# Splitting the value product of a two-pass cross attention into two steps and reordering a block

### What does this kernel compute?

```python
q = _fq_sym(q * scale); k = _fq_sym(k); v = _fq_sym(v, axis=2)
attn = softmax(einsum('bhqd,bhkd->bhqk', q, k))     # over 12000 keys
attn = _fq_unsigned(attn, axis=-1)                  # round(attn / (max / 255)) * (max / 255)
out = einsum('bhqk,bhkd->bhqd', attn, v) @ Wp + bp
```

### What was edited?

The function `product` becomes two. `total_product` holds the four float32 sums and waits for the exponentials alone; `value_product` holds the value products, waits for the rounded tiles and signals `pv`. In a block each of the two sums now stands between two fills of score banks, and the first value product stands behind the third of the four scores, where it stood ahead of it before. All else, the six slots and their waits among it, stays.

```diff
-ORDER = (("score", 0), ("score", 1), ("pair", 0), ("product", 0), ("one", 0), ("pair", 2), ("score", 2), ("score", 3),
-         ("mixed", 0), ("product", 1), ("one", 1))
+ORDER = (("score", 0), ("one", 0), ("total", 0), ("pair", 0), ("score", 1), ("score", 2), ("mixed", 0), ("total", 1),
+         ("pair", 2), ("value", 0), ("score", 3), ("value", 1), ("one", 1))
...
-                def product(b):
+                def total_product(b):
                     pair, at = divmod(b, KT // 2)
-                    pe.wait_ge(s["rounded"], 2 * b + 2)
+                    pe.wait_ge(s["exp"], 2 * b + 2)
                     if at == 0 and pair > 0:
                         pe.wait_ge(s["pv_sb"], pair)
                     for g in range(4):
...
+                def value_product(b):
+
+                    pair, at = divmod(b, KT // 2)
+                    pe.wait_ge(s["rounded"], 2 * b + 2)
                     for g in range(4):
...
-                        elif what == "product" and n // 2 + i >= PRODUCT_LAG:
-                            product(n // 2 + i - PRODUCT_LAG)
+                        elif what == "total" and n // 2 + i >= PRODUCT_LAG:
+                            total_product(n // 2 + i - PRODUCT_LAG)
+                        elif what == "value" and n // 2 + i >= PRODUCT_LAG:
+                            value_product(n // 2 + i - PRODUCT_LAG)
```

More of the change, by code:

```diff
@@ L482, in steps @@
     for what, i in ORDER:
-        if what in ("pair", "one", "mixed") and scoring or what in ("score", "product") and again:
+        if what in ("pair", "one", "mixed") and scoring or what in ("score", "total", "value") and again:
             yield what, i
@@ L1045, in _ @@
                 for b in range(PAIRS * KT // 2 - PRODUCT_LAG, PAIRS * KT // 2):
-                    product(b)
+                    total_product(b)
+                    value_product(b)
                 fold_groups(PAIRS - 1)
```

### Where does the old version spend its time?

One profiled execution on the slowest core, in us unless ns is written; L12 is line 12 of the kernel. 1 busy time (PEld: TensorE's weight loads), 2 busy tenths in 40 slices (PEclk: granted clock), 3 DMA queues, 4 the chain that ended last, 5 costly groups with the idle time before them and its releaser, 6 DMA issues. The chain is left out here.

```text
span 1937.3 us, 40808 instructions
## 1 busy us (share of the span) xinstructions
PE 1805.5 (93%) x16285; PEld 949.8 (49%) x16285; DVE 1345.0 (69%) x2345; ACT 1116.3 (58%) x1665; POOL 967.1 (50%) x1021
## 2 busy tenths in 40 slices
PE   7989999989999999999999999999999898888898
PEld 3476888856665333333333333333333356666554
DVE  1353777775667998999999999999910255677622
ACT  2170566645623776777777677777777446565311
POOL 1010455559811887878788787877877410000000
PEclk9999999989999999999999999999999999899999
DMA  6002443466664111101110110110011063244000
GB/s 225 0 2 51 120 122 111 128 164 178 187 187 133 25 21 25 25 13 25 25 22 16 25 26 13 25 26 1 1 39 34 23 178 118 75 172 156 3 1 10
DMA packets 87355, 132.33 MB, mean 68 GB/s; under 512 B 9047, under 2 KB 70875, under 8 KB 86812
## 3 DMA queue, kind: packets, MB, share of 16 engines
q1 hardware_dynamic: 86316, 128.39, 24.2%
q10 hardware_dynamic: 864, 1.51, 0.3%
HBM read 89.78 MB, written 38.55 MB: 66 GB/s over the span
## 5 line engine op out<-in xcount | busy, mean ns | idle before, releaser
L1145 DVE TENSOR_REDUCE c_top<-c_ps 128x1 f32<-128x500 f32 x1344 | 828.3, 671 | 82.1 <-PE c_ps L891 40.7
L810 POOL TENSOR_SCALAR c_values<-c_values 125x896 f16<-125x896 f32 x768 | 719.8, 937 | 256.3 <-ACT c_values L1361 222.9
L1361 ACT ACTIVATE c_values<-c_ps 125x896 f32<-125x896 f32 x768 | 660.6, 915 | 241.4 <-PE c_ps L968 241.1
L980 PE MATMUL c_ps<-c_values,c_total 125*32 125x448 f32 x3072 | 370.4, 553 | 1.5 <-POOL c_values L810 1.5
L891 PE MATMUL c_ps<-kx,c_qx 64*128 64x500 f16 x1152 | 313.8, 383 | 15.5 <-DVE c_top L1145 7.8
L968 PE MATMUL c_ps<-c_qx,kx 64*125 64x448 f16 x1536 | 253.1, 362 | 5.3 <-ACT c_values L1361 4.6
L891 PEld LDWEIGHTS c_ps<-kx,c_qx 64*128 64x128 f16 x1152 | 82.3, 93 | 279.3 <-DVE c_top L1145 220.8
L831 PE MATMUL c_ps<-shared_w,c_rows 128*125 128x256 f32 x768 | 183.1, 381 | 0.0
L831 PEld LDWEIGHTS c_ps<-shared_w,c_rows 128*125 128x125 f32 x768 | 145.0, 189 | 24.0 <-issue 0.2
L985 PE MATMUL c_ps<-c_values 125*16 125x448 f16 x1536 | 144.0, 353 | 0.0
L968 PEld LDWEIGHTS c_ps<-c_qx,kx 64*125 64x125 f16 x1536 | 111.1, 135 | 60.1 <-ACT c_values L1361 25.7
(11 more groups left out here) (281 smaller groups left out, 2160.4 us busy)
## 6 DMA issues: line engine op xcount, KB each, us to landing
c_rows<-in_ctx_T SPq DMA_DIRECT2D x96, 250.0 KB, 3.3
kx<-k_parts SPq DMA_DIRECT2D x192, 93.8 KB, 3.6
v<-c_halves SPq DMA_DIRECT2D x48, 265.6 KB
c_v<-v SPq DMA_DIRECT2D x16, 796.9 KB
k_parts<-c_parts SPq DMA_DIRECT2D x48, 250.0 KB, 2.7
k_T<-c_kback SPq DMA_DIRECT2D x48, 250.0 KB, 5.3
c_kT<-k_T SPq DMA_DIRECT2D x16, 750.0 KB
f_wgu<-in_f_Wgu SPq DMA_DIRECT2D x2, 1408.0 KB, 17.2
```

Source lines behind the costliest of these rows:

```text
L810: nc.gpsimd.tensor_scalar(probs[:, n % SLOTS], expo[:, n % SLOTS], ROUND_AT, 1.0, ALU.add, ALU.mult).then_inc(s["rounded"], 1)
L980: nc.tensor.matmul(ps[32 * g:32 * g + 32, 3, 0:TOKENS], total[:], expo[:, n % SLOTS, g % 2, :], start=(at == 0), stop=False, skip_group_ch ...
L1145: nc.vector.tensor_reduce(top[:, pair % 2, tile, at:at + 1], ring(n)[:, 0:BLOCK], AX.X, ALU.max)\
L1361: nc.scalar.activation(expo[:, n % SLOTS], ps[0:KP, 4 + 2 * (n % 2):6 + 2 * (n % 2), 0:TOKENS], ACT.Exp, scale=UNSCALE, bias=LN255).then_i ...
```

### What were the times without the change?

| | before |
|---|---|
| median of 3 runs | 1949.62 us (1945.59 to 1950.49) |
| profiled execution | 1939.06 us, span 1937.3 us |
| TensorE busy (PE) | 1805.5 us, 93% |
| VectorE busy (DVE) | 1345.0 us, 69% |
| ScalarE busy (ACT) | 1116.3 us, 58% |
| GpSimd busy (POOL) | 967.1 us, 50% |

### Did it help?

Change in run time: +4.9%.

| | before | after |
|---|---|---|
| median | 1947.61 us (1942.37 to 1950.49, 4 runs) | 2039.11 us (2034.56 to 2049.55, 4 runs) |
| ratio to before, 95% interval | | 1.0487 (1.045 to 1.0524) |
| profiled execution | 1939.06 us, span 1937.3 us | 2049.55 us, span 2047.8 us |

What follows compares the result with a forecast made beforehand. VectorE was taken as nearly the limit before, a loop of waits after: 4.60 us plus about 0.05 against 4.53 us a block, about 20 us over 166 blocks, partly hidden, so 18 us slower, 1968 us, range 1932 to 1988.

Steps and rivals of the forecast that it cites:

- this ring: Blocks 26 to 191: third exponential needs the slot the first value product frees; next block's first score waits for it; 4.60 us.
- what VectorE wins: Plain blocks: breaking up the products removes most of VectorE's gaps, worth up to 0.23 us a block.
- the size of the ring: Plain block: 1.39 us through ScalarE and 3.21 us of TensorE's work, together 4.60 us.
- The part through ScalarE: Value product 0.37 us, about 0.05 to ScalarE, exponential 0.915, about 0.05 back: 1.39 us.
- TensorE's part: From the waiting first score to the next first value product: scores, banks, two sums and a pair, 3.21 us.
- The 0.05 us expected beside the ring for the third score: In a block, the third score waits for the first exponential, lengthening 4.60 us to 4.65 us.
- TensorE would stand still for the score: During the 1.39 us through ScalarE, TensorE has only about 0.6 us of work, then stands still.
- the ring alone was at stake: In plain blocks the loop sets about 4.65 us a block; VectorE has room and no longer limits.
- the 4.30 us that the prediction gave VectorE: Plain block before the change: seven maxima at 0.614 us each take 4.30 us of 4.53 us, nearly the limit.
- the gain of up to 38 us: Breaking up the products removes most of VectorE's gaps: up to 38 us over 166 blocks.
- the last 26 blocks, without the first pass, come out level: Blocks at the end, where the first pass no longer runs: about no change in time.
- a part is hidden: Blocks that also cut the maxima hide some of the about 20 us lost over 166 blocks.

### Why was the prediction right in its cause and wrong in its size?

**The main cause of the slowdown is a ring of waits through the six slots.** The new order puts the first value product behind both float sums, and this product frees the slot in which ScalarE writes the block's third exponential. The next block's first score needs that exponential. With eight slots and nothing else changed, the changed kernel took 1956.75 us instead of 2039.11 us: 82.4 of the 91.5 us are gone, and what is left is 0.31% (0.17 to 0.45%) above the kernel before, as measured beside it. Eight slots in the kernel before changed nothing (ratio 1.0008, 0.9982 to 1.0034), so it is not that more slots are better in themselves. Moving that one product ahead of the third score, with six slots, took off 60 us (1979.04 us). The new order of scores and banks without the split, each value product directly behind its sum, took 1972.16 us, so it costs 1.0% by itself and does not explain the 4.9% of the change.

- **That the new order makes this ring, and that it would outweigh what VectorE wins: right.** ScalarE's waiting for the value product went from none to 133.0 us in 600 us, and VectorE's idle time before its maxima rose from 37.9 to 77.7 us although each sum now stands between banks.
- **The step that failed: the size of the ring.** The forecast was 4.60 us for the ring and 4.65 us for the block, where the kernel before takes 4.53 us; over 166 blocks that is 20 us. The block took 5.10 us. The part through ScalarE was nearly right: 1.45 us against 1.39 us, and the difference lies between the value product's start and the exponential, 0.48 us instead of 0.42 us. TensorE's part, from the first score to the next value product, was put at 3.21 us and took 3.65 us. It was summed from stretches of the old order, in which a sum is followed by its value product 0.78 us after its start. In the new order a sum is followed by a bank, and the bank starts after 0.89 us, both times. The stretch from the first of these banks to the second sum took 1.01 us against 0.90, the last pair of banks 0.32 against 0.25, the first score and bank 0.54 against 0.50. These are 0.44 us, and with 0.06 us in ScalarE's part they make the 0.50 us that the ring was short. The 0.05 us expected beside the ring for the third score did not show. The ring and the longer work of TensorE thus act together: the longer work lies inside the ring. How much a ring at the forecast length would have cost, no run shows.
- **Where the longer work comes from: in part open.** A sum is 0.78 us long up to a value product and 0.89 us up to a bank. The 0.89 us is the same with six and with eight slots and with the split in the old order, so it is no wait that changes with the order. TensorEngine Tiling (Array Packing) of the Trainium skill, under Key Properties, says that "Changing tiling mode (not just tile) drains the TensorE". The sums and value products here use 32-column tiles, the banks 64-row tiles or the whole array, so by that rule the changed kernel drains at each place where it puts one between the others. The trace agrees with it in the 0.11 us between the two lengths. The Trainium skill gives no time for a drain there, and no run sets a drain apart from another cost of the change of kind.
- **That TensorE would stand still for the score: right**, and it cost more than the idle time alone. Without the wait the last bank, the first score and the next bank overlap and reach the sum in 0.54 us; with it they take 1.06 us. This difference of 0.52 us is the whole of the step from 5.10 to 4.58 us a block that eight slots bring.
- **That the ring alone was at stake: not quite.** The longer work of TensorE is also a cause of its own, a smaller one. With the value products split off in the old order, where no such ring exists, the kernel took 1976.58 us, 1.2% above the kernel before, at 4.74 us a block against 4.53. With eight slots in the changed order TensorE also sets the block, at 4.58 us, so the 4.30 us that the prediction gave VectorE for a block's seven maxima came into reach in no run. Nor did the gain of up to 38 us that it expected from breaking up the products: even without the ring, with eight slots, VectorE idled 36.3 us before its maxima in 600 us, against 37.9 us before.
- **That the last 26 blocks, without the first pass, come out level: wrong.** They wait in the same ring, in which TensorE idles 0.44 us ahead of a score (0.22 us in the kernel before), and took 129.3 us, 9.8 us more. With eight slots in the changed kernel they took 117.2 us, against 119.5 us before the change, so their loss goes with the ring too. From the first exponential to the last maximum the loss was 81.0 us; 166 blocks of 0.57 us would be 95 us. As forecast, a part is hidden: of the 165 stretches from one block's third exponential to the next block's, the 14 around a change of head pair, which took 5.4 to 7.9 us before, became 3 us shorter together.

### What carries over to other kernels?

When a consumer is moved back in an engine's order, follow the buffer that it frees: if the producer's wait for it ends in work that stands ahead of the consumer in the next round, the two form a ring, and a round takes at least its length, however idle each engine looks. Sum such a ring from pairs of neighbours as they stand in the new order, since a matmul's cost until the next one depends on what comes next. Splitting work finely to feed another engine has a price on the engine that is split: here 1.2% with the split alone, and no run showed a gain.

### What was not expected of the hardware?

A float sum took 0.78 us up to a value product and 0.89 us up to a bank, and each bank or value product put between others of another kind took about 0.3 us from its start to the next start. A bank, a score and a bank on 64 rows each overlapped so far that the three took 0.54 us together, where the score and one bank behind a wait took the same 0.54 us. And with whole products in the new order, VectorE idled 0.24 us and TensorE 0.18 us in the same block: with a ring of three banks neither was the limit all the time.
